# A megakernel layer whose weight work is re-placed: other slots for the w1 and w2 blocks, one w2 sum a step, diagonals spread over steps

## Chip, cores and metric

One Trainium2 chip, eight cores, all running the same program on two batch rows each. The metric is the device time of the slowest core in microseconds, as a median over runs. Engines: PE (TensorE), DVE (VectorE), ACT (ScalarE), POOL (GpSimd), SP (SyncE, which issues the DMAs).

## What is computed

One layer on x of 16 x 2048 x 1024: a layer norm, a low-rank retention attention, and a feed-forward whose two matrices are ternary. Cut to what matters here:

```python
def weight_quant(w):
    scale = 1.0 / jnp.clip(jnp.mean(jnp.abs(w)), 1e-05)
    return jnp.clip(jnp.round(w * scale), -1, 1) / scale
...
h = bit_linear(x, w1)                 # 1024 -> 4096, x and w1 quantised
h = depthwise_conv1d(h, conv_w, conv_b)   # 3 taps along the sequence
h = jax.nn.silu(h)
return bit_linear(h, w2)              # 4096 -> 1024, h and w2 quantised
...
g = _silu(ffn(xn)); x = x + s * g     # s is the attention's result
```

The scale of a matrix is the mean of all its absolute values, so no block of w1 or w2 can be quantised before every block of that matrix has been loaded and summed.

## The kernel before

Each core does its 4096 rows in 16 groups of 256 rows. Time is a written-out list of phases p = -2 to 18 with 16 steps m each; step number k is 16 p + m. In phase p the first product of group p runs (`f1`, L385, hidden pair m of 16, into psA and psB by turns; DVE evicts it in `evict`, L709). The depthwise convolution of group i and pair n runs at step 16 (i + 1) + n + 3 (`cv`, L410): on PE three diagonal matrices a channel block, `diag`, which POOL builds at L1193; ACT's `silu` (L993) empties it, and `magnitudes` (L1026) and DVE's `absmax_h` (L742) gather the row maxima. The second product (`f2`, L424, into psE and psF) of group i starts at step 16 (i + 2) + 8, so the very first one at step 40 (p = 2, m = 8). Attention and norm of group p + 1 and p + 2 fill single steps (`misc` on PE, L361 to L538).

The weights are loaded as 16 blocks of 1 MB each, w1 in 16 and w2 in 16. w1 is summed in phase -1 and quantised in phase 0 (`quant_w(0, j)` at step j - 2 on DVE; blocks 1, 5, 9, 13 are first scaled by ACT in `scale_w`, L908, the other 12, `W1_ALONE`, are done by DVE alone with two instructions, L589 and L587). The raw blocks lie in 19 `slots`: memory that belongs to something later (the rings of h, `diag`, the quantised matrices, g and xres). A slot can be refilled when its block is used up. w2 does not fit beside w1: its 16 blocks are loaded once to be summed (`sum_w2`, L976 on ACT), and 10 of them (`W2_AGAIN`) a second time to be quantised. `W2_FIRST` and `W2_SLOT1` give blocks and slots of the first pass, `W2_SLOT2` the slots of the second, `W2_ORDER` the order in which DVE quantises (`quant_w(1, ...)`); 6 of the 16 (`W2_ALONE`, places 2, 4, 7, 9, 12, 14) are done by DVE alone. SP issues the loads in program order, and each waits until its slot is free: in phase 0 on a w1 block quantised (`w1q`) or a w2 block summed (`ws2`), in the second pass on a w2 block quantised (`w2q`). SP's list also holds the loads of x (L336), each of which waits for four norms on ACT (`xn`).

Before, the w2 sums run at steps 3 to 12 one a step, then two a step at 14, 15 and 16. PE adds them over partitions at step 20 (L478, into psH), DVE makes the mean at step 21 (`mean_w`), ACT scales place j at step 21 + j and DVE quantises it at step 22 + j, in both engines at the head of the step. The second loads stand at steps 23 to 32. POOL builds the 16 diagonals in one row at step 8, right behind `newton` of group 2 (L1137 to L1148: fourteen small instructions whose result ACT's `norm` waits for). After that POOL's list has `right_edge` (L1164, L1167) and `left_edge` (L1178, every odd step of a phase), each of which waits for evictions and lets two convolution steps go.

## Time and profile before

| what | value |
|---|---|
| median of 3 runs (lowest, highest) | 1208.9 us (1208.65, 1210.72) |
| the profiled execution | 1209.13 us |
| its span, first to last instruction, core 4, the slowest | 1207.6 us |
| spans of the eight cores | 1202.7 to 1207.6 us |
| PE busy | 1077.6 us, 89% |
| DVE busy | 968.1 us, 80% |
| ACT busy | 763.8 us, 63% |
| POOL busy | 152.6 us, 13% |
| DMA: mean rate, read from HBM | 81 GB/s, 79.56 MB |

How to read it: the page's 40 slices of 30 us show PE at 9 tenths from the ninth slice to the last but three, and at 1 to 7 tenths in the first seven. The DMA is at 8 or 9 tenths in the first two or three slices only.

### The profile page before, as it was taken

The numbers are of one execution on the slowest core, as the hardware profiler recorded it, in microseconds if no ns is written. First come the engines' busy times: TensorE is split into PE (matmuls) and PEld (weight loads), VectorE is DVE, ScalarE is ACT, GpSimd is POOL, SyncE is SP. The second block draws the span as 40 slices with busy tenths as digits, with TensorE's granted clock in tenths as the row PEclk, the third lists the DMA queues.
The fourth block names the chain that finished last, engine by engine and source line by source line (L and its number), as shares of the span: only waits on it lengthen the run. The fifth ranks groups of instructions, "written<-read, shape, count | busy, mean of one in ns | idle before, by whom it ended". The sixth has DMA issues, their size and how long they took to land.

```text
span 1207.6 us, 24472 instructions; the slowest of 8 cores (1202.7 to 1207.6 us)
## 1 busy us (share of the span) xinstructions
PE 1077.6 (89%) x7878; PEld 753.3 (62%) x7910; DVE 968.1 (80%) x1714; ACT 763.8 (63%) x1251; POOL 152.6 (13%) x389
## 2 busy tenths in 40 slices
PE   1147677899999999999999999999999999999887
PEld 1035466676776777777676767777677676766333
DVE  3768667848889898989888888989898988878873
ACT  4456788666767667675757675767666675636630
POOL 0003820201102020202010110102020200000000
PEclk9998899899999999999999999999999999999999
DMA  8965826211211112121102121211212110011111
GB/s 281 337 226 198 277 101 214 88 36 36 71 36 50 58 36 71 36 71 36 51 21 71 36 71 36 71 36 36 71 36 71 36 36 25 12 36 49 57 65 58
DMA packets 20028, 97.90 MB, mean 81 GB/s; under 512 B 1984, under 2 KB 1984, under 8 KB 14400
## 3 DMA queue, kind: packets, MB, share of 16 engines
q1 hardware_dynamic: 19904, 96.35, 23.4%
q8 instruction: 66, 1.08, 0.4%
q14 instruction: 58, 0.48, 0.1%
HBM read 79.56 MB, written 16.78 MB: 80 GB/s over the span
## 4 chain that ended last, share of the span: by engine, by line
PE 77%; DVE 7%; DMA 4%; issue 4%; POOL 4%; ACT 2%; SPq 1%; DVEq 0%; POOLq 0%; ACTq 0%
PE psE L424 17%; PE psF L424 17%; PE psA L385 16%; PE psB L385 16%; PE psD L410 3%; PE psC L410 3%; DMA sb_raw<-w1r 3%; POOL sb_diag L1193 2%; DMA sb_raw<-w2r 1%; PE psG L471 1%; SPq L287 1%; PE psG L361 1%; PE psH L361 1%; DVE sb_h L775 1%; DVE sb_bst L612 1%
## 5 line engine op out<-in xcount | busy, mean ns | idle before, releaser
L424 PE MATMUL psE<-sb_w2q,sb_h 128*128 128x512 fp8e4 x1024 | 388.0, 379 | 12.3 <-ACT sb_g L1049 6.6
L424 PE MATMUL psF<-sb_w2q,sb_h 128*128 128x512 fp8e4 x1024 | 388.1, 379 | 0.0
L385 PE MATMUL psA<-sb_xqT,sb_w1q 128*128 128x256 bf16 x2048 | 251.9, 278 | 8.0 <-DVE sb_h L709 6.1
L385 PE MATMUL psB<-sb_xqT,sb_w1q 128*128 128x256 bf16 x2048 | 246.2, 274 | 11.6 <-DVE sb_h L709 11.6
L385 PEld LDWEIGHTS psA<-sb_xqT,sb_w1q 128*128 128x128 fp8e4 x2048 | 203.4, 100 | 59.0 <-issue 9.4
L385 PEld LDWEIGHTS psB<-sb_xqT,sb_w1q 128*128 128x128 fp8e4 x2048 | 200.4, 98 | 60.2 <-issue 13.6
L424 PEld LDWEIGHTS psE<-sb_w2q,sb_h 128*128 128x128 f16 x1024 | 100.1, 98 | 114.2 <-issue 17.6
L775 DVE TENSOR_TENSOR sb_h<-sb_h,sb_rb 128x1024 int16<-128x1024 f16 x128 | 156.3, 1221 | 8.5 <-ACT sb_rb L908 3.3
L424 PEld LDWEIGHTS psF<-sb_w2q,sb_h 128*128 128x128 f16 x1024 | 100.1, 98 | 96.8
L730 DVE SCALAR_TENSOR_TENSOR sb_yv<-sb_h,sb_small,sb_yv 128x256 f32<-128x256 f16 x252 | 122.0, 484 | 27.7 <-DVE sb_yv L726 1.8
L908 ACT ACTIVATE sb_yv<-sb_h,sb_small 128x256 f32<-128x256 f16 x252 | 136.1, 589 | 0.0
L709 DVE TENSOR_TENSOR sb_h<-psA,sb_scolb 128x512 f16<-128x512 f32 x128 | 87.9, 687 | 55.5 <-PE psA L385 37.1
L1178 POOL COPY sb_h<-sb_h 128x4 f16<-128x4 f16 x112 | 30.2, 270 | 768.7 <-DVE sb_h L709 768.7
L1026 ACT ACTIVATE sb_absb<-sb_h 128x1024 f16<-128x1024 f16 x112 | 118.4, 1057 | 12.5 <-DVE sb_acc L742 2.9
L726 DVE SCALAR_TENSOR_TENSOR sb_yv<-sb_h,sb_small,sb_yv 128x256 f32<-128x256 f16 x252 | 120.4, 478 | 0.7 <-issue 0.2
L993 ACT ACTIVATE sb_h<-psD,sb_small 128x256 f16<-128x256 f32 x130 | 54.6, 472 | 99.2 <-PE psD L410 98.9
L709 DVE TENSOR_TENSOR sb_h<-psB,sb_scolb 128x512 f16<-128x512 f32 x128 | 87.8, 686 | 32.9 <-PE psB L385 32.8
L993 ACT ACTIVATE sb_h<-psC,sb_small 128x256 f16<-128x256 f32 x130 | 54.4, 470 | 91.7 <-PE psC L410 91.4
L986 ACT ACTIVATE sb_h<-sb_yv 128x512 f16<-128x512 f32 x126 | 79.4, 630 | 34.5 <-DVE sb_yv L730 34.5
L742 DVE TENSOR_TENSOR sb_acc<-sb_acc,sb_absb 128x1024 f16<-128x1024 f16 x112 | 76.6, 684 | 0.0
L1049 ACT ACTIVATE sb_g<-psE,sb_cols 128x512 f32<-128x512 f32 x32 | 22.0, 687 | 65.5 <-PE psF L424 65.5
L410 PE MATMUL psC<-sb_h,sb_diag 128*128 128x256 f16 x390 | 53.5, 272 | 4.3 <-POOL sb_h L1178 3.1
(137 smaller groups left out, 1234.3 us busy)
## 6 DMA issues: line engine op xcount, KB each, us to landing
sb_raw<-w2r SPq DMA_DIRECT2D x26, 1024.0 KB, 6.4
sb_xin<-x SPq DMA_DIRECT2D x16, 1024.0 KB, 5.3
sb_raw<-w1r SPq DMA_DIRECT2D x16, 1024.0 KB, 24.4
sb_xres<-x SPq DMA_DIRECT2D x32, 512.0 KB, 4.1
out<-sb_g SPq DMA_DIRECT2D x32, 512.0 KB, 2.9
sb_wide<-wide SPq DMA_DIRECT2D x1, 1536.0 KB, 14.5
sb_small<-small SPq DMA_DIRECT2D x1, 385.5 KB, 15.7
```

Source lines behind the costliest of these rows:

```text
L385: mm = t.matmul(out=psAB[m % 2][:, cc * 256:(cc + 1) * 256], lhsT=w1q[:, 2 * m + cc, dk, :], rhs=xqT[p % 2][:, dk, :], start=(dk == 0), st ...
L410: mm = t.matmul(out=psCD[q % 2][:, cc * 256:(cc + 1) * 256], lhsT=diag[:, (2 * j + cc) * 3 + kk, :], rhs=ring[i % 3][:, 2 * n + cc, kk + 1 ...
L424: mm = t.matmul(out=bank[:, 0:512], lhsT=ring[i % 3][:, c, 2 + tl * 128: 130 + tl * 128], rhs=w2q[:, c, o:o + 512], start=(c == 0), stop=( ...
L709: v.tensor_tensor(out=ring[p % 3][:, 2 * m:2 * m + 2, 2:GT + 2], in0=psAB[m % 2][:, 0:512].rearrange("p (a q) -> p a q", a=2), in1=scolb[p ...
L726: v.scalar_tensor_tensor(out=y, in0=ring[i % 3][:, c, 1:GT + 1], scalar=convw[:, 3 * c:3 * c + 1], in1=y, op0=ALU.mult, op1=ALU.add).then_ ...
L730: inst = v.scalar_tensor_tensor(out=y, in0=ring[i % 3][:, c, 3:GT + 3], scalar=convw[:, 3 * c + 2:3 * c + 3], in1=y, op0=ALU.mult, op1=ALU ...
L742: v.tensor_tensor(out=acc[:, :, :], in0=acc[:, :, :], in1=absb[:, :, :], op=ALU.max).then_inc(S["acc"], 1)
L775: v.tensor_tensor(out=hv.bitcast(I16), in0=hv, in1=rb.ap().unsqueeze(1).broadcast_to([128, 4, GT]), op=ALU.mult).then_inc(S["qm"], 1)
L908: return s.activation(out=out, in_=in_, func=AF.Identity, **kw)
L986: s.activation(out=ring[i % 3][:, 2 * n:2 * n + 2, 2:GT + 2], in_=yv[q % NYV][:, :, :], func=AF.Silu).then_inc(S["sil"], 1)
L993: inst = s.activation(out=ring[i % 3][:, 2 * n + cc, 2:GT + 2], in_=psCD[q % 2][:, cc * 256:(cc + 1) * 256], func=AF.Silu, bias=convb[:, 2 ...
L1026: s.activation(out=(absb if b else acc)[:, :, :], in_=ring[i % 3][:, 4 * b:4 * b + 4, 2:GT + 2], func=AF.Abs).then_inc(S["abs"], 1)
```

## The change

Four tables change, and with them the places of the w2 work:

- the w1 blocks lie in other slots, so that w2's first pass uses slots 13 and 14 by turns (memory of g and xres) and waits on sums as often as on quantised w1 blocks;
- sum k runs at step k + 1, last in ACT's step; PE adds the sums at step 17, into psE; the mean is made at step 17; scaling is at step 18 + j and quantising at 19 + j, last in the step (places 13 to 15: first in DVE's step); second loads at steps 20 to 29;
- the second pass goes round slots 4, 5, 13 with one use of slot 12, where before its last four loads went to slots 5 and 13 by turns;
- ACT scales w1 blocks four steps ahead and not two; POOL builds diagonal n at step 14 + n; `f2` of the first group waits for all of w2.

```diff
-W1_SLOT = [0, 1, 6, 16, 7, 8, 2, 17, 3, 4, 5, 18, 9, 10, 11, 12]
+W1_SLOT = [0, 1, 9, 16, 10, 4, 11, 17, 5, 12, 6, 18, 7, 2, 3, 8]
-W2_FIRST = [6, 7, 8, 9, 10, 11, 12, 13, 14, 15, 3, 4, 0, 1, 2, 5]
-W2_SLOT1 = [13, 14, 6, 7, 8, 2, 3, 4, 5, 9, 4, 5, 10, 11, 12, 13]
+W2_FIRST = [6, 7, 8, 9, 0, 10, 1, 11, 12, 13, 2, 14, 15, 4, 5, 3]
+W2_SLOT1 = [13, 14, 13, 14, 10, 4, 11, 13, 14, 5, 12, 4, 14, 5, 13, 4]
-W2_SLOT2 = [4, 5, 13, 4, 5, 13, 5, 13, 5, 13]
+W2_SLOT2 = [4, 5, 13, 12, 4, 5, 13, 4, 5, 13]
...
-                if 23 <= t < 33:
-                    k = t - 23
+                if 20 <= t < 30:
+                    k = t - 20
...
             if q == 0:
                 t.wait_ge(S["gate"], 2 * (2 * i + tl))
+                if i == 0 and tl == 0:
+                    t.wait_ge(S["w2q"], 16)
...
-            if m == 4 and p == 1:
+            if m == 1 and p == 1:
                 t.wait_ge(S["ws2"], 16)
-                t.wait_ge(S["te"], 4 * e + 2)
-                t.matmul(out=psH[:, 0:16], lhsT=onem[:, :],
+                t.matmul(out=psE[:, 0:16], lhsT=onem[:, :],
...
-            if p == 1 and m == 0:
-                v.wait_ge(S["ws2"], 7)
+            if p in (0, 1) and m in (0, 7):
+                v.wait_ge(S["w1q"], (15 if m else 14) if p else m // 7 + 1)
             if p == 2 and m in (0, 7):
-                v.wait_ge(S["w2q"], 16 if m else 11)
+                v.wait_ge(S["w2q"], 15 if m else 14)
...
-                j = 16 * p + m - 22
-                if 0 <= j < 16:
+                j = 16 * p + m - 19
+                if 13 <= j < 16:
                     quant_w(1, W2_ORDER[j])
...
-                if p == 1 and m == 5:
-                    mean_w(1, psH, 2)
...
+                if p == 1 and m == 1:
+                    mean_w(1, psE, 2)
+                if 0 <= j < 13:
+                    quant_w(1, W2_ORDER[j])
...
-                        scale_w(0, 1)
-                    if m < 14:
-                        scale_w(0, m + 2)
-                if 3 <= k < 3 + W2_PASS:
-                    sum_w2(k - 3)
-                if 14 <= k < 17:
-                    sum_w2(2 * k - 18)
-                    sum_w2(2 * k - 17)
-                if 0 <= k - 21 < 16:
-                    scale_w(1, W2_ORDER[k - 21])
+                        for j in (1, 2, 3):
+                            scale_w(0, j)
+                    if m < 12:
+                        scale_w(0, m + 4)
...
+                if 0 <= k - 1 < 16:
+                    sum_w2(k - 1)
+                if 0 <= k - 18 < 16:
+                    scale_w(1, W2_ORDER[k - 18])
...
                 if 1 <= p <= NG and m % 2 == 1:
                     left_edge(p - 1, m // 2)
+                n = 16 * p + m - 14
+                if 0 <= n < NP:
+                    if n == 0:
+                        gp.wait_ge(S["w1q"], 16)
+                    j = DIAG.index(n)
+                    gp.tensor_tensor(
+                        out=diag[:, 6 * j:6 * j + 6, :],
...
```

ACT from step 12 of phase 0 to the start of phase 1, before (L976 is a w2 sum, `sb_xn` and `sb_xnb` the norms of group 2, `sb_xqT` and `sb_xnT` the turned inputs that `f1` and the attention of the next phase wait for):

```order
L908 ACTIVATE sb_xqT_80<-psH 128x8x128
L908 ACTIVATE sb_xn_76<-sb_xin,sb_cols 128x1024
L908 ACTIVATE sb_xqT_80<-psG 128x8x128
L908 ACTIVATE sb_xnb<-sb_xin,sb_cols 128x1024
L976 ACTIVATE sb_w2q,sb_sums<-sb_raw_61 128x2048
L976 ACTIVATE sb_w2q,sb_sums<-sb_raw_62 128x2048
L976 ACTIVATE sb_w2q,sb_sums<-sb_raw_67 128x2048
L976 ACTIVATE sb_w2q,sb_sums<-sb_raw_68 128x2048
L976 ACTIVATE sb_w2q,sb_sums<-sb_raw_69 128x2048
L976 ACTIVATE sb_w2q,sb_sums<-sb_raw_70 128x2048
L908 ACTIVATE sb_xnT<-psG 128x8x128
L908 ACTIVATE sb_xnT<-psH 128x8x128
```

The same stretch in the changed kernel:

```order
L908 ACTIVATE sb_xqT_80<-psH 128x8x128
L908 ACTIVATE sb_xn_76<-sb_xin,sb_cols 128x1024
L976 ACTIVATE sb_raw_61,sb_sums<-sb_raw_61 128x2048
L908 ACTIVATE sb_xqT_80<-psG 128x8x128
L908 ACTIVATE sb_xnb<-sb_xin,sb_cols 128x1024
L976 ACTIVATE sb_raw_71,sb_sums<-sb_raw_71 128x2048
L976 ACTIVATE sb_w2q,sb_sums<-sb_raw_62 128x2048
L976 ACTIVATE sb_w2q,sb_sums<-sb_raw_70 128x2048
L976 ACTIVATE sb_w2q,sb_sums<-sb_raw_61 128x2048
L908 ACTIVATE sb_xnT<-psG 128x8x128
L908 ACTIVATE sb_xnT<-psH 128x8x128
L908 ACTIVATE sb_raw_61<-sb_raw_61,sb_cols 128x2048
```

Before, six sums stand in one row between the last norm and `sb_xnT`; in the changed kernel the stretch holds five, one of them among the norms and four in a row (the sixth has moved ahead of the piece), and the first scaling of a w2 block follows `sb_xnT` at once.

POOL from step 8 of phase 0 into phase 1, before (L1193 a diagonal, L1164 and L1167 right edges, L1178 a left edge, L1137 the first of the Newton steps of group 3):

```order
L1164 MEMSET sb_h_44 128x32
L1193 TENSOR_TENSOR sb_diag<-sb_small 128x768 x16
L1167 COPY sb_h_45<-sb_h_44 128x32
L1178 COPY sb_h_44<-sb_h_45 128x4 x4
L1137 TENSOR_TENSOR sb_cols<-sb_cols 128x2
```

And in the changed kernel, from step 17, the first left edge, to the Newton steps (L1176 is the left edge there, L1194 the diagonal, L1135 to L1146 the Newton steps):

```order
L1176 COPY sb_h_44<-sb_h_45 128x4
L1194 TENSOR_TENSOR sb_diag<-sb_small 128x768 x2
L1176 COPY sb_h_44<-sb_h_45 128x4
L1194 TENSOR_TENSOR sb_diag<-sb_small 128x768 x2
L1176 COPY sb_h_44<-sb_h_45 128x4
L1194 TENSOR_TENSOR sb_diag<-sb_small 128x768 x2
L1176 COPY sb_h_44<-sb_h_45 128x4
L1194 TENSOR_TENSOR sb_diag<-sb_small 128x768
L1135 TENSOR_TENSOR sb_cols<-sb_cols 128x2
```

Three diagonals stand ahead of this piece; these seven stand between the left edges, which before followed one another without anything between, and one of them stands right ahead of the Newton steps. The end of the Newton steps in the changed kernel:

```order
L1144 TENSOR_TENSOR sb_cols<-sb_mv,sb_cols 128x2
L1146 TENSOR_SCALAR sb_cols<-sb_cols 128x2
L1194 TENSOR_TENSOR sb_diag<-sb_small 128x768
L1176 COPY sb_h_44<-sb_h_45 128x4
L1194 TENSOR_TENSOR sb_diag<-sb_small 128x768 x2
L1176 COPY sb_h_44<-sb_h_45 128x4
```

One more diagonal stands between the Newton steps and the next left edge, and five more come after it, two of them in this piece.

## Rows read from the trace of the kernel before

**Rows 1.** Windows, core 4: each engine's busy us (instructions), clock, DMA share, GB/s

```profile
151.84:214.48 62.64, 46.13 (x407) 38.69 (x408) 46.11 (x66) 51.84 (x72) 10.90 (x23) 0.94 0.49 166
214.48:232.12 17.64, 15.89 (x129) 13.20 (x130) 13.52 (x29) 12.48 (x25) 0.61 (x3) 0.91 0.30 98
232.12:1180.00 947.88, 934.09 (x6799) 645.01 (x6830) 804.19 (x1490) 608.62 (x1045) 97.33 (x297) 1.00 0.14 47
```

**Rows 2.** Timeline of PE: start, us, instruction, [idle before <-releaser]

```profile
151.84 0.66 PE L369 MATMUL psG<-sb_small,sb_cols 128*128 128x128 f32 x2 [3.71 <-ACT sb_xnT L908]
...
214.48 0.66 PE L369 MATMUL psG<-sb_small,sb_cols 128*128 128x128 f32 x2 [8.76 <-ACT sb_xnT L908]
...
219.72 1.91 PE L385 MATMUL psB<-sb_xqT,sb_w1q 128*128 128x256 bf16 x16
...
232.12 0.38 PE L424 MATMUL psE<-sb_w2q,sb_h 128*128 128x512 fp8e4 x1 [1.75 <-DVE sb_h L781]
```

**Rows 3.** Timeline of ACT, the end of phase 0 and the start of phase 1

```profile
119.12 1.24 ACT L908 ACTIVATE sb_xn<-sb_xin,sb_cols 128x1024 f32<-128x1024 f32 x1 [2.99 <-POOL sb_cols L1148]
...
142.08 1.91 ACT L976 ACTIVATE sb_w2q<-sb_raw 128x2048 fp8e4<-128x2048 f32 x1 [0.87 <-DMA sb_raw<-w2r]
...
147.76 1.91 ACT L976 ACTIVATE sb_w2q<-sb_raw 128x2048 fp8e4<-128x2048 f32 x1 [3.68 <-DMA sb_raw<-w2r]
```

**Rows 4.** Groups of ACT by shape, 119 to 148 us: xcount | busy, mean ns | idle

```profile
L976 ACT ACTIVATE sb_w2q<-sb_raw 128x2048 fp8e4<-128x2048 f32 x6 | 11.4, 1908 | 6.2 <-DMA sb_raw<-w2r 6.1
...
L908 ACT ACTIVATE sb_xqT<-psG 128x1024 bf16<-128x1024 bf16 x1 | 1.0, 1006 | 0.0
```

**Rows 5.** Timeline of SP's queue: issue of x and of the last first-pass block

```profile
134.43 0.39 SPq L336 DMA_DIRECT2D sb_xin<-x  x1
134.90 67.44 SPq L291 DMA_DIRECT2D sb_raw<-w2r  x9
```

**Rows 6.** Chain of waits: start, us, what (a load from its issue to landing)

```profile
212.92 6.62 DMA sb_raw<-w2r
```

**Rows 7.** Waits of DVE, 151.84 to 214.48 us: total, times, longest

```profile
DVE sb_h L709 <- PE psA L385: 9.4, 1, 9.4
DVE sb_w2q L589 <- ACT sb_raw L908: 5.9, 5, 2.5
...
DVE sb_raw L589 <- DMA sb_raw<-w2r: 1.2, 1, 1.2
```

**Rows 8.** Groups of DVE by shape, 160 to 212 us

```profile
L589 DVE TENSOR_SCALAR sb_w2q<-sb_raw 128x2048 fp8e4<-128x2048 int16 x9 | 11.0, 1225 | 6.0 <-ACT sb_raw L908 5.9
L589 DVE TENSOR_SCALAR sb_raw<-sb_raw,sb_cols 128x2048 int16<-128x2048 f32 x5 | 6.4, 1283 | 1.7 <-DMA sb_raw<-w2r 1.2 <-DVE sb_acc L742 0.5
```

**Rows 9.** Timeline of DVE: the mean of w2 at step 21 and what follows it

```profile
160.32 0.16 DVE L657 TENSOR_REDUCE sb_cols<-psH 128x1 f32<-128x16 f32 x1
...
161.25 1.29 DVE L612 BATCH_NORM_STATS2 sb_bst<-sb_xin 128x6 f32<-128x512 f32 x2 [0.24 <-DVE sb_cols L662]
```

**Rows 10.** Timeline of DVE, quantising w1 blocks while POOL builds the diagonals

```profile
122.36 1.93 DVE L589 TENSOR_SCALAR sb_w1q<-sb_raw 128x2048 fp8e4<-128x2048 int16 x1 [3.67 <-ACT sb_raw L908]
...
131.63 2.31 DVE L587 TENSOR_SCALAR sb_w1q<-sb_raw 128x2048 fp8e4<-128x2048 int16 x1
```

**Rows 11.** The diagonals, line L1193, all 16: ns min/median/max

```profile
L1193 POOL TENSOR_TENSOR sb_diag<-sb_small x16: 1463/1470/2451, 118.9 to 145.2; 128x768 f16<-128x768 f32 x16
```

**Rows 12.** Timeline of POOL around the Newton steps of phase 1

```profile
169.66 0.20 POOL L1178 COPY sb_h<-sb_h 128x4 f16<-128x4 f16 x1 [8.92 <-DVE sb_h L709]
...
179.72 0.22 POOL L1148 TENSOR_SCALAR sb_cols<-sb_cols 128x2 f32<-128x2 f32 x1 [0.16 <-POOL sb_cols L1146]
179.87 0.20 POOL L1178 COPY sb_h<-sb_h 128x4 f16<-128x4 f16 x1
```

**Rows 13.** Timelines of ACT and then DVE: a late scaling, and place 15

```profile
209.44 2.00 ACT L908 ACTIVATE sb_raw<-sb_raw,sb_cols 128x2048 int16<-128x2048 f32 x1 [5.42 <-DMA sb_raw<-w2r]
...
221.85 1.23 DVE L589 TENSOR_SCALAR sb_w2q<-sb_raw 128x2048 fp8e4<-128x2048 int16 x1 [1.60 <-ACT sb_raw L908]
```

More of the change, by code:

```diff
@@ L77, in on_pe @@
     return i < FULL or n in T_PAIRS
-W1_SLOT = [0, 1, 6, 16, 7, 8, 2, 17, 3, 4, 5, 18, 9, 10, 11, 12]
+W1_SLOT = [0, 1, 9, 16, 10, 4, 11, 17, 5, 12, 6, 18, 7, 2, 3, 8]
 W1_ACT = [2, 4, 7, 9, 12, 14]
 N_SUM1 = 17
-W2_FIRST = [6, 7, 8, 9, 10, 11, 12, 13, 14, 15, 3, 4, 0, 1, 2, 5]
-W2_SLOT1 = [13, 14, 6, 7, 8, 2, 3, 4, 5, 9, 4, 5, 10, 11, 12, 13]
+W2_FIRST = [6, 7, 8, 9, 0, 10, 1, 11, 12, 13, 2, 14, 15, 4, 5, 3]
+W2_SLOT1 = [13, 14, 13, 14, 10, 4, 11, 13, 14, 5, 12, 4, 14, 5, 13, 4]
 W2_AGAIN = [6, 7, 8, 9, 10, 11, 12, 13, 14, 15]
-W2_SLOT2 = [4, 5, 13, 4, 5, 13, 5, 13, 5, 13]
+W2_SLOT2 = [4, 5, 13, 12, 4, 5, 13, 4, 5, 13]
 W2_ORDER = [3, 0, 4, 5, 1, 2] + W2_AGAIN
-W2_PASS = 10
 W1_ALONE = [0, 2, 3, 4, 6, 7, 8, 10, 11, 12, 14, 15]
@@ L524, in misc @@
                     t.wait_ge(S["sb"], 2 * e)
-                if p == 1:
-                    t.wait_ge(S["w2m"], 1)
                 if p == 2:
@@ L970, in sum_w2 @@
             s.wait_ge(S["raw%d" % sl], loads_of(sl, k + 1))
-            if k >= W2_PASS:
+            if W2_FIRST[k] not in W2_AGAIN:
                 s.wait_ge(S["ws2"], k)
@@ L1157, in right_edge @@
         def right_edge(i):
-            if i == 1:
-                gp.wait_ge(S["ws2"], 7)
+            if i < 2:
+                gp.wait_ge(S["w1q"], 15 if i else 2)
             if first(i):
@@ L1188, in gpsimd_program @@
                     right_edge(0)
-                    gp.wait_ge(S["w1q"], 1 + W1_SLOT.index(8))
-                    gp.wait_ge(S["ws2"], 5)
-                    for n in range(NP):
-                        j = DIAG.index(n)
-                        gp.tensor_tensor(
-                            out=diag[:, 6 * j:6 * j + 6, :],
-                            in0=eyef.unsqueeze(1).broadcast_to([128, 6, 128]),
-                            in1=convw[:, 6 * n:6 * n + 6].unsqueeze(2
-                                ).broadcast_to([128, 6, 128]),
-                            op=ALU.mult).then_inc(S["dg"], 1)
                 if 1 <= p <= NG and m % 2 == 1:
                     left_edge(p - 1, m // 2)
+                n = 16 * p + m - 14
[5 more added lines that the diff above has]
+                        out=diag[:, 6 * j:6 * j + 6, :],
+                        in0=eyef.unsqueeze(1).broadcast_to([128, 6, 128]),
+                        in1=convw[:, 6 * n:6 * n + 6].unsqueeze(2
+                            ).broadcast_to([128, 6, 128]),
+                        op=ALU.mult).then_inc(S["dg"], 1)
                 if m == 7 and 0 <= p + 2 < NG:
```

## Prediction

> **What bounds the kernel now.** I read the windows first. From 232.12 us on PE is busy 934 of 948 us at full clock [rows 1]: nothing that the change moves lies there, and the end of the kernel is the start of that stretch plus a constant. 232.12 is the first matmul of `f2`, step 40 [rows 2]. So the question is how early PE gets to step 40. The 62.6 us before it, from the row transpose (L369) of step 19 to that of step 35, have PE at 46.1, DVE at 46.1 and ACT at 51.8 busy [rows 1]: no engine is full, they wait for each other in turn. The last 17.6 us have PE at 15.9. The PE timeline says where its time goes: 3.7 us ahead of the transpose at 151.84 and 8.8 us ahead of the one at 214.48, both put down to ACT's `sb_xnT`, and 1.75 us ahead of `f2` [rows 2]. ACT was late the first time because its last w2 sum started at 147.76 after 3.7 us of waiting for a block [rows 3]; the second time because a scaling at 209.44 had waited 5.4 us for a second-pass block [rows 13]. Both are waits for a load into a slot that came free late. I follow three terms, with their joints at the two transposes and at `f2`, all against the profiled execution's 1209.1 us (the median is 1208.9, so no correction is made).
>
> **Term A, up to the transpose of step 19.** The head of this is `newton` of group 2, which the change leaves where it is: the norm starts at 119.12 when POOL has ended [rows 3]. From there ACT's list holds, in the new order, four norms of 1.24, two turned copies of 1.0 and seven sums of 1.9 [rows 3, 4]: 5.0 + 2.0 + 13.4 = 20.4, so by its own work ACT is done with the sums at 139.5. But the last block is behind a load of x in SP's list, as before, and that load waits for the fourth norm: 119.1 + 5.0 + 2.0 + three sums 5.7 = 131.8. A load alone takes 6.6 us [rows 6]; the second megabyte of the pair adds 2.8, half of the 5.7 between the sums at 142.08 and 147.76, between which the pair landed [rows 3, 5]. The last block is there at 131.8 + 6.6 + 2.8 = 141.2 and summed at 143.1. The mean's matmul stands now at step 17, and behind it on PE's list are steps 18 and 19: two first products at 1.9 [rows 2] with transposes and evictions between, for which I take 6.3 us (about 1 of it because PE has idled; the granted clock after the long wait at 214 is 0.91 on average [rows 1]). The transpose comes at 149.4 and not 151.84: **A = -2.4**. Bounds: sums by ACT's work alone (-6.0), and the pair taking as long as before, 147.76 - 134.90 = 12.9 us from issue [rows 3, 5], which gives +1.5. What phase 0 itself gains does not count: DVE's wait of 3.7 us for a scaled w1 block [rows 10] goes, since ACT scales four steps ahead and no longer behind the norm that waits for POOL, and `f1` of step 16 can start some 5 us earlier; all of it runs into the wait for the last sum.
>
> **Term B, transpose to transpose, 62.6 us before.** I count DVE. Its work was 46.1 [rows 1]. Places 14 and 15 of w2 come into the stretch (before they were quantised after it): 2.5 for 14, which DVE does alone with one of 1.3 and one of 1.2, and 1.2 for 15 [rows 8]: +3.7. The mean leaves it: 161.25 - 160.32, -0.9 [rows 9]. The diagonals 5 to 15 come beside it. While POOL built them before, DVE's int16 to fp8 instruction took 1.9 to 2.3 us and not 1.2 [rows 10, 8], and a diagonal took 2.45 at its longest and 1.46 at its shortest [rows 11]: each that meets a DVE instruction costs DVE up to 1.1 us and itself 1.0. The floor is nothing, where they fall beside evictions from PSUM and statistics; the ceiling is eleven times 1.1, 12 us. I take 0.5 each, 5.5, since a diagonal starts right behind a left edge, which starts right behind an eviction, and that is where DVE's quantising now stands. The Trainium skill (SBUF — State Buffer, section "SBUF: two separate sides") says of DVE and GpSimd that "The shared pair is an exclusive lock, not a bandwidth split": by it every one of the eleven that meets such an instruction holds it for up to its whole length, and the sum would go towards the ceiling, 6 us later; the rows' 2.3 and 2.45 look like such turn-taking. DVE's work is then 46.1 + 3.7 - 0.9 + 5.5 = 54.4.
>
> Its idle time was 62.6 - 46.1 = 16.5. The wait of 9.4 that ended at step 20 [rows 7] lies with about 5.3 in the stretch; place 0 is now quantised inside it, which leaves 4.1. Waits for scaled blocks and for loads were 5.9 and 1.2 [rows 7]. With three slots in rotation a load has two steps to come, about 2 x 3.9 us (62.6 over 16 steps) against 6.6 for the load [rows 6] and, for places 13 and 15, ACT's scaling of 2.0 [rows 13] as well: short by 0.8 to 1.2 us, so I leave 1.2. The other 4.1 stay, less 0.6 that hung on the mean. Idle 4.1 + 1.2 + 3.5 = 8.8, and the stretch is 63.2: **B = +0.6**. The bounds are -4.9 (diagonals for nothing) and +7.1 (all eleven). Two waits are inside this and cost nothing as long as it is 63 us long. POOL's Newton steps of group 3 took from 169.84 to 179.9, and the left edge behind them let PE's step 27 go [rows 12]; now a diagonal is ahead of them and one behind, 1.5 to 2.5 us each [rows 11], against a start that term A has moved forward by 2.4. That edge comes at about 181 and not 179.87, and ACT's norm and PE's convolution with it; DVE has places 6 and 7 to do meanwhile. SP's load of x at step 30 stands behind the last w2 load and is wanted at step 37 only.
>
> **Term C, transpose of step 35 to `f2`, 17.6 us.** Steps 36 and 37 no longer hold w2 work. Before, the eviction of step 37 waited for place 15, quantised until 221.85 + 1.15 = 223.0 [rows 13], though its product, started at 219.72, was done at about 221.6 [rows 2]; from 223.0 DVE works without a gap to `f2` at 232.12. So **C = -1.4**. At most -1.9 with PE at full clock, at least nothing, if DVE is then late from its evictions of step 35. Slots, the bank of the mean (psE, which nothing uses before step 40) and `f2`'s wait for all of w2 (place 15 is done some 20 us before) cost nothing.
>
> **Sum:** -2.4 + 0.6 - 1.4 = -3.2, from 1209.1 to **1205.9 us**.
>
> **Rivals.** (1) *The blocks' loads were all of it* (18%): the diagonals fall beside evictions, B is near -4.9, and A is better than -2.4: 1209.1 - 2.4 - 4.9 - 1.4 = 1200.4. For it: POOL was idle nearly all of phase 1, 10.9 us busy in 62.6 [rows 1]. Against it: left edges tie each pair of diagonals to the moment after an eviction. (2) *The mean is not ready at step 17* (27%): the pair of loads takes 12.9 us again, A is +1.5, PE stands in step 17 for what it stood in step 19, and the rest is as forecast: 1209.1 + 1.5 + 0.6 - 1.4 = 1209.8, no change. The order of SP's list, x ahead of the last block, speaks for it; that two other blocks were in flight with the pair before speaks against. (3) *POOL and DVE take turns all through steps 19 to 29* (18%): each diagonal costs DVE 1.1 us, B is +7.1 and not +0.6; that is 1205.9 + 6.5 = 1212.4, and up to 2 us more where the two around Newton grow by 1.0 each and PE's step 27 waits for them. From 0.8 us a diagonal the gain is spent (5.5 + 3.2 = 8.7 over eleven); from 1.0 each it is slower by 2.4. The forecast keeps 37%.
>
> **Numbers.** A measurement of this kernel can tell about 0.2%, 2.4 us, from no change. Faster by more: the forecast and rival 1, 55%. Within: rival 2, 27%. Slower: rival 3, 18%. The range takes most of rival 1 and of rival 3: 1199.5 to 1212.0.
>
> **What would show it.** Right: `f2` first at about 229 us; the last w2 sum's end near 143; the transposes near 149.4 and 212.6; no wait above 1.5 us for second-pass blocks on ACT; int16 to fp8 instructions of 2 us and more among those of steps 19 to 29, about half of them. Wrong in A: a last sum near 147. Wrong in B: these instructions all at 1.2, or nearly all at 2.3 with the left edge of step 25 past 183. Wrong altogether: PE with idle time behind `f2`, so that the end does not move with its start.

## The result: slower by about half a per cent

Five runs of the changed kernel have a median of 1214.86 us (four lie between 1214.17 and 1215.56; the fifth, at 1364.89, in which four of the cores show a lower granted clock, is left out of the ratio), beside 1208.9 (1207.99 to 1211.12) before. The ratio is 1.0047, interval 1.0035 to 1.0059: **5.7 us slower**, outside the range given and on the other side of no change than the forecast. The profiled execution took 1215.6 us, with a span of 1214.0 on core 4, the same core as before.

The windows of the changed kernel, core 4, cut at the same instructions as in [rows 1], with phase 0 ahead of them (columns as there):

```profile
73.88:150.93 77.05, 52.66 (x397) 41.87 (x398) 54.76 (x74) 53.93 (x60) 18.57 (x22) 0.84 0.66 213
150.93:220.04 69.11, 49.72 (x408) 40.63 (x406) 52.39 (x65) 53.12 (x75) 29.73 (x34) 0.88 0.51 175
220.04:237.40 17.36, 16.20 (x129) 13.56 (x130) 11.40 (x28) 10.28 (x22) 1.15 (x5) 0.87 0.01 4
237.40:1186.00 948.60, 937.00 (x6828) 645.29 (x6829) 804.60 (x1489) 608.57 (x1045) 97.00 (x297) 1.00 0.14 47
```

The long last stretch is as it was, so the place was read rightly: the end moves with the first matmul of `f2`, which came at 237.40 and not 232.12. It is all in one window, from transpose to transpose: 69.11 us where it was 62.64, 6.5 more, of which the windows around it give 1.2 back. POOL's busy time there went from 10.9 to 29.7 (most of the new 18.8 are the eleven diagonals), DVE's from 46.1 to 52.4, and DVE's idle time (the window less its busy time) *stayed* at 16.7 (16.5 before).

PE's timeline of the changed kernel (as in [rows 2]; line numbers have moved by one or two):

```profile
143.14 0.58 PE L478 MATMUL psE<-sb_sums,sb_small 128*128 128x16 f32 x2 [9.07 <-ACT sb_w2q L976]
143.56 3.57 PE L384 MATMUL psA<-sb_xqT,sb_w1q 128*128 128x256 bf16 x16
146.93 1.06 PE L360 MATMUL psH<-sb_eye_b,sb_xnb 128*128 128x128 bf16 x8
147.78 2.65 PE L384 MATMUL psB<-sb_xqT,sb_w1q 128*128 128x256 bf16 x16
...
150.93 0.38 PE L368 MATMUL psG<-sb_small,sb_cols 128*128 128x128 f32 x2
...
184.51 1.44 PE L409 MATMUL psC<-sb_h,sb_diag 128*128 128x256 f16 x6 [5.13 <-POOL sb_h L1176]
...
220.04 0.66 PE L368 MATMUL psG<-sb_small,sb_cols 128*128 128x128 f32 x2 [5.11 <-DVE sb_cols L585]
...
237.40 0.38 PE L425 MATMUL psE<-sb_w2q,sb_h 128*128 128x512 fp8e4 x1 [1.17 <-DVE sb_h L779]
```

The wait ahead of the transpose of step 19 has become one ahead of the mean's matmul, and is longer (9.07 us). In the middle stands a wait of 5.13 us for POOL's left edge; it was 1.93 before and ended at 180.44. POOL's timeline of the changed kernel shows why that edge was late (compare [rows 12], where `newton` stands right behind the first edge):

```profile
169.78 0.20 POOL L1176 COPY sb_h<-sb_h 128x4 f16<-128x4 f16 x1 [7.64 <-DVE sb_h L707]
169.93 1.98 POOL L1194 TENSOR_TENSOR sb_diag<-sb_small 128x768 f16<-128x768 f32 x1
171.87 1.17 POOL L1135 TENSOR_TENSOR sb_cols<-sb_cols 128x2 f32<-128x2 f32 x1
...
182.35 0.22 POOL L1146 TENSOR_SCALAR sb_cols<-sb_cols 128x2 f32<-128x2 f32 x1 [0.16 <-POOL sb_cols L1144]
182.53 1.47 POOL L1194 TENSOR_TENSOR sb_diag<-sb_small 128x768 f16<-128x768 f32 x1
183.94 0.20 POOL L1176 COPY sb_h<-sb_h 128x4 f16<-128x4 f16 x1
```

From edge to edge it is now 14.16 us and was 10.21: one diagonal ahead of Newton's steps (1.98), one behind (1.47), and some 0.5 because Newton's own steps took 10.7 instead of 10.1. POOL has no idle time between 169.78 and 191.4 but Newton's own gaps of 0.16.

One more wait stands ahead of the second transpose. DVE's timeline of the changed kernel:

```profile
216.23 1.23 DVE L587 TENSOR_SCALAR sb_w2q<-sb_raw 128x2048 fp8e4<-128x2048 int16 x1 [2.29 <-ACT sb_raw L908]
217.37 0.68 DVE L707 TENSOR_TENSOR sb_h<-psA,sb_scolb 128x512 f16<-128x512 f32 x1
217.97 1.21 DVE L625 TENSOR_REDUCE sb_cols<-sb_xn 128x1 f32<-128x1024 f32 x1
...
219.66 0.23 DVE L585 TENSOR_SCALAR sb_cols<-sb_cols 128x2 f32<-128x2 f32 x1
```

The first row is place 15 of w2, late because ACT scaled it late, and ACT because its load was late:

```profile
214.05 2.00 ACT L908 ACTIVATE sb_raw<-sb_raw,sb_cols 128x2048 int16<-128x2048 f32 x1 [4.48 <-DMA sb_raw<-w2r]
```

Behind it stand an eviction, the maximum of x (L625) and the column (L585) that the transpose of step 35 waited 5.11 us for. Before the change, place 15 was quantised *behind* that transpose, at 221.85 [rows 13].

### The profile page after: what moved, and what is told of

The parts are those of the page before. It is cut to its first block, busy times and chain, and to the rows that moved or that the text cites. A ratio compares the mean times of both kernels' runs of the same rounds, so it can differ in the third digit from the quotient of the medians.

```text
span 1214.0 us, 24505 instructions; the slowest of 8 cores (1205.4 to 1214.0 us)
## 1 busy us (share of the span) xinstructions
PE 1086.3 (89%) x7910; PEld 757.4 (62%) x7910; DVE 968.8 (80%) x1714; ACT 764.1 (63%) x1251; POOL 152.2 (13%) x389
## 4 chain that ended last, share of the span: by engine, by line
PE 78%; DVE 7%; DMA 5%; issue 4%; ACT 3%; POOL 2%; SPq 1%; DVEq 0%; POOLq 0%; ACTq 0%
PE psE L425 17%; PE psF L425 17%; PE psA L384 17%; PE psB L384 16%; PE psD L409 3%; PE psC L409 3%; DMA sb_raw<-w1r 3%; DMA sb_raw<-w2r 1%; PE psG L472 1%; PE psH L360 1%; DVE sb_h L773 1%; SPq L286 1%; PE psG L360 1%; DVE sb_raw L587 1%; DVE sb_bst L610 1%
## 5 line engine op out<-in xcount | busy, mean ns | idle before, releaser
L384 PE MATMUL psA<-sb_xqT,sb_w1q 128*128 128x256 bf16 x2048 | 255.1, 280 | 7.2 <-DVE sb_h L707 5.3
L1176 POOL COPY sb_h<-sb_h 128x4 f16<-128x4 f16 x112 | 31.2, 278 | 766.4 <-DVE sb_h L707 766.4
L1026 ACT ACTIVATE sb_absb<-sb_h 128x1024 f16<-128x1024 f16 x112 | 118.4, 1057 | 11.8 <-DVE sb_acc L740 2.5
```

The lines of the kernel that those rows point to most:

```text
L384: mm = t.matmul(out=psAB[m % 2][:, cc * 256:(cc + 1) * 256], lhsT=w1q[:, 2 * m + cc, dk, :], rhs=xqT[p % 2][:, dk, :], start=(dk == 0), st ...
L1026: s.activation(out=(absb if b else acc)[:, :, :], in_=ring[i % 3][:, 4 * b:4 * b + 4, 2:GT + 2], func=AF.Abs).then_inc(S["abs"], 1)
```

## The experiments

The theory after the profile was **the chain**: the two diagonals in POOL's list around Newton delay the left edge of step 25, and with it everything behind. The rival was **the turns**: the diagonals lengthen DVE's instructions all through the stretch, and DVE is what PE waits for. Three more things were open: why term A had brought almost nothing, whether the late place 15 costs anything, and whether a better version exists.

Each kernel was timed in five rounds beside the kernel before. To read them with one eye, this table cuts the profiled execution of each (the slowest core's) at POOL's left edges of steps 23 and 25. *start* is the first matmul of `f1` of step 0, *T19* and *T35* are the row transposes, *E23* and *E25* the left edges; all in us, each worked out as the difference of two starts in a timeline.

| kernel | start to T19 | T19 to E23 | E23 to E25 | E25 to T35 | T35 to `f2` | sum | median of runs | ratio (95%) |
|---|---|---|---|---|---|---|---|---|
| before | 76.79 | 17.82 | 10.21 | 34.61 | 17.64 | 157.07 | 1208.90 | 1 |
| changed | 77.05 | 18.85 | 14.16 | 36.10 | 17.36 | 163.52 | 1214.86 | 1.0047 (1.0035 to 1.0059) |
| control | 75.84 | 18.86 | 14.16 | 36.32 | 17.28 | 162.46 | 1213.41 | 1.0033 (1.0021 to 1.0045) |
| b_spread | 75.32 | 18.93 | 14.46 | 36.05 | 16.94 | 161.70 | 1215.19 | 1.0045 (1.0032 to 1.0058) |
| d_row | 76.65 | 17.43 | 9.40 | 35.47 | 16.91 | 155.86 | 1207.92 | 0.9986 (0.9977 to 0.9995) |
| d_clear | 74.44 | 20.46 | 9.40 | 35.06 | 16.91 | 156.27 | 1210.30 | 1.0000 (0.9991 to 1.0009) |
| x_last | 72.21 | 18.93 | 14.16 | 35.49 | 17.49 | 158.28 | 1209.18 | 0.9996 (0.9987 to 1.0005) |
| d_row_x_last | 76.17 | 17.72 | 9.38 | 34.17 | 16.91 | 154.35 | 1206.76 | 0.9979 (0.9970 to 0.9987) |
| b_x_last | 74.79 | 17.22 | 10.21 | 35.09 | 18.36 | 155.67 | 1206.13 | 0.9969 (0.9957 to 0.9982) |
| split_x_last | 73.90 | 17.47 | 9.40 | 34.36 | 17.59 | 152.72 | 1205.48 | 0.9962 (0.9950 to 0.9975) |
| mean18 | 72.42 | 18.85 | 14.16 | 35.60 | 18.10 | 159.13 | 1210.46 | 1.0006 (0.9997 to 1.0016) |
| split_mean18 | 72.06 | 18.77 | 9.40 | 35.41 | 16.91 | 152.55 | 1203.80 | 0.9950 (0.9936 to 0.9964) |
| late15 | 74.86 | 19.30 | 14.14 | 32.02 | 15.25 | 155.57 | 1210.73 | 0.9985 (0.9976 to 0.9995) |
| best_late15 | 70.72 | 17.24 | 9.41 | 32.60 | 15.24 | 145.21 | 1199.80 | 0.9903 (0.9888 to 0.9917) |

The sums follow the ratios, mostly to within 2 us; the profile is one execution and the median is over several, so a difference of a microsecond in one column is not more than a hint. Kernels were run on more than one chip (the kernel before took 1212.3 beside the last two), so ratios are compared, not medians.

**d_row: the changed kernel with all 16 diagonals in a row again, at step 14.**

```diff
+DIAG_STEP = [14] * NP
...
-                n = 16 * p + m - 14
-                if 0 <= n < NP:
+                for n in range(NP):
+                    if DIAG_STEP[n] != 16 * p + m:
+                        continue
```

> The changed kernel with all 16 diagonals in one row at step 14, where POOL builds them while DVE waits for the last w2 sum. Theory POOL (the diagonals beside the Newton steps of group 3 and beside DVE's quantising are what costs): the left edge of step 25 comes 4 us earlier, near 180, int16 to fp8 instructions of steps 19 to 29 are back at 1.2 us, the stretch between the transposes of steps 19 and 35 shrinks from 69.1 to about 62, and the time is about 7 us below the changed kernel's 1214.9: 1208. Rival ORDER (w2 work last in a step, and the mean at step 17 that holds PE, are what costs): no more than 1.5 us comes back, 1213.5.

1207.9 us, ratio 0.9986: everything the change lost is back, and 1.7 us more. With the diagonals out of it, the rest of the change is a small gain.

**d_clear: spread as in the change, but the diagonals around Newton (numbers 9 and 10) put at step 22 with number 8.**

```diff
+DIAG_STEP = [14, 15, 16, 17, 18, 19, 20, 21, 22, 22, 22, 25, 26, 27, 28, 29]
```

> The changed kernel with diagonals 9 and 10 moved to step 22, where POOL stood idle from 162.1 to 169.8 us, so that nothing stands between the left edges of steps 23 and 25 but the Newton steps; all else, and the number of diagonals beside DVE, as in the changed kernel. If it is the serial chain on POOL (one diagonal of 2.0 ahead, one of 1.5 behind): 3 us or so below the changed kernel, 1212. If it is the taking of turns with DVE: less than 1 us below, 1214. The difference between this run and d_row is then the price of the turns.

1210.3 us, ratio 1.0000. Both numbers that were written down are too high: the chain is worth more than the 3 us of the theory. Its window, and under it that of d_row, transpose to transpose:

```profile
148.90:213.82 64.92, 47.17 (x407) 39.40 (x406) 56.47 (x65) 53.56 (x75) 31.89 (x34) 0.92 0.53 186
```

```profile
150.14:212.44 62.30, 45.43 (x407) 38.31 (x406) 48.10 (x65) 52.68 (x75) 11.66 (x23) 0.97 0.58 194
```

Against d_row, where no diagonal is beside it, DVE is 8.4 us longer at work here (56.47 - 48.10), and only 4.3 longer in the changed kernel (52.39 - 48.10). So d_clear has *twice* the turns of the change, and is still faster by 0.0033 to 0.0047 of the time, 4 to 6 us. The lengthening of DVE's instructions is therefore not the main price. Nor does it show behind the edge: four DVE instructions of 1.9 to 2.5 us stand there in d_clear, and E25 to T35 is 35.06, where d_row without any took 35.47. What is left of the turns is the difference of d_clear and d_row, 0.0014 or 1.7 us; it shows in the column T19 to E23 (20.46 against 17.43), where four diagonals in 7.89 us stand beside the work ahead of the edge.

**b_spread: the kernel before with nothing changed but the diagonals,** one a step from step 14.

```diff
+                n = 16 * p + m - 14
+                if 0 <= n < NP:
+                    if n == 0:
+                        gp.wait_ge(S["w1q"], 1 + W1_SLOT.index(8))
+                        gp.wait_ge(S["ws2"], 5)
+                    j = DIAG.index(n)
```

> The kernel before with one part of the change alone: diagonal n at step 14 + n and not all sixteen at step 8. Theory POOL: the left edge of step 25 is 3 to 4 us late and DVE loses 1 to 3 us to turns with POOL; against that DVE's quantising in phase 0 gets its 3.8 us back, but that runs into the wait for the last sum. So 4 to 6 us slower, 1214. If the spread diagonals cost only together with the earlier w2 work (whose instructions stand beside them from step 19 on and not from step 22): within 2 us of before, 1210.

1215.2 us, ratio 1.0045: the whole loss, in the kernel before. POOL's timeline of it has the same chain, the two diagonals at 1.98 and 1.47 again and Newton's steps at 11.0, with all other work in its old place:

```profile
168.72 0.20 POOL L1178 COPY sb_h<-sb_h 128x4 f16<-128x4 f16 x1 [6.64 <-DVE sb_h L709]
168.86 1.98 POOL L1197 TENSOR_TENSOR sb_diag<-sb_small 128x768 f16<-128x768 f32 x1
170.80 1.17 POOL L1137 TENSOR_TENSOR sb_cols<-sb_cols 128x2 f32<-128x2 f32 x1
...
181.77 1.47 POOL L1197 TENSOR_TENSOR sb_diag<-sb_small 128x768 f16<-128x768 f32 x1
183.18 0.20 POOL L1178 COPY sb_h<-sb_h 128x4 f16<-128x4 f16 x1
```

**control: the changed kernel again,** on the chip of b_spread, b_x_last and split_x_last.

> The changed kernel as it is, beside the kernel before on the chip of the runs of this call: 1.0047 of before, about 1215. If it were near 1.001, the gains of the four runs so far, which were taken against a figure of another session, would be smaller by as much.

1213.4 us, 1.0033, where 1.0047 was expected. The two measurements of the changed kernel put the loss at 4.0 and at 5.7 us; their intervals overlap.

**x_last: the changed kernel with the load of x for group 3 behind the last block of w2 in SP's list.**

```diff
-                if p >= 0 and m == 14 and p + 3 < NG:
+                if p >= 0 and m == (14 if p else 15) and p + 3 < NG:
```

> The changed kernel with the load of x for group 3 behind the load of the last first-pass w2 block on SP's list, not ahead of it. The last sum waited 4.6 us for that block. If the wait for the sum at step 17 still decides the start of phase 1: the sum ends 4.5 us earlier, PE's idle stretch before the mean's matmul shrinks from 9.1 to under 5, and the time is 3 to 4.5 us lower, 1211. If the stretch behind it (POOL's chain at steps 23 to 25, bound by DVE's statistics) is what holds the end: the same head start is there at step 20 and under 1 us of it is left at step 40, 1214.

1209.2 us, 0.9996: better by 0.0037, 4.5 us, against the control. That is the upper end of the 3 to 4.5 us written down. PE's rows for the mean's matmul, in the control and then in x_last:

```profile
141.29 0.58 PE L478 MATMUL psE<-sb_sums,sb_small 128*128 128x16 f32 x2 [8.43 <-ACT sb_w2q L976]
```

```profile
138.01 0.58 PE L478 MATMUL psE<-sb_sums,sb_small 128*128 128x16 f32 x2 [4.85 <-ACT sb_w2q L976]
```

It comes 3.3 us earlier after the start of phase 0 (138.01 - 73.34 against 141.29 - 73.28), the transpose 3.6 earlier, and behind it nothing is given back: a head start at T19 goes through to the end. The block is no longer what the last sum waits for: ACT waited 3.99 us for it in the control, and in x_last starts that sum at 135.86 without a wait.

**d_row_x_last: both edits.**

> Both edits. If the two causes are separate links of one chain, their gains add: 7 + 3.5, about 1204.5, below the kernel before. If the diagonals in a row (24 us from step 14) now end after the sum and hold the first left edge, the second gain is lost: 1208 as d_row.

1206.8 us, 0.9979, 0.0007 better than d_row. They do not add up. The sums are early, but now the 16 diagonals in a row are what step 18 meets: on PE the first convolution of phase 1 (L410, 149.01) had waited 5.73 us for POOL's left edge, and T19 is back at 150.24.

**b_x_last: the same move of the load in the kernel before.**

> The kernel before with the load of x for group 3 behind the load of the last w2 block. The last sum starts at 145 and not at 147.8, the diagonals end at 146.6 and so PE's wait at 151.8 shrinks by 2 to 2.8 us: 1207. If DVE's statistics and the Newton steps of phase 1 absorb it, as the queue of POOL is bound by them and not by the sum: under 1 us, 1209.

1206.1 us, 0.9969. The late load of the last block cost the kernel before 3.8 us; one line gives them back without any of the change.

**split_x_last: x_last with seven diagonals at step 14 and nine at step 17,** clear both of the first edges and of Newton.

```diff
+DIAG_STEP = [14] * 7 + [17] * 9
```

> The changed kernel with x behind the last w2 block and the diagonals in two rows: seven at step 14 and nine at step 17, behind the first left edge. In d_row_x_last the first left edge waited for the whole row and PE stood 5.7 us at 149.0. Here the edge is there at about 137; if that wait was the end of the chain, the transpose of step 19 comes 4 us earlier, near 146, and 2 to 4 us of it are left at the end: 1203.5. If the chain from step 19 on is bound by DVE in any case, 1206 as d_row_x_last.

1205.5 us, 0.9962. The first left edge comes at 133.75 and T19 at 147.38, 2.3 us sooner after the start of phase 0 than in d_row_x_last and not 4; 2.1 us of time are gained. The rival's 1206 is nearer than the theory's 1203.5.

**mean18: the changed kernel with the mean's matmul at step 18 of PE's list** in place of 17, so that ready products stand ahead of the wait.

```diff
-            if m == 1 and p == 1:
+            if m == 2 and p == 1:
```

> The changed kernel with one row of PE moved: the matmul that adds the w2 sums stands in step 18, behind that step's first product and transposes, and not in step 17 ahead of them. The theory on term A is that the 9.1 us wait at step 17 cost twice: the two steps' first products and the transposes, 2.4 us of work at full clock, came after it, and came at a granted clock of 0.61 (7.8 us from the mean's matmul to the transpose of step 19, for which 6.3 was set). Moved, about 3 us of that go, the transpose of step 19 is near 148 and the time near 1211; what stands between step 20 and step 25 may swallow part of it. The rival, that all of the loss is in POOL's list: under 1 us, 1213.

1210.5 us, 1.0006, which is 0.0027 or 3.3 us better than the control. Its PE timeline:

```profile
134.04 1.91 PE L384 MATMUL psA<-sb_xqT,sb_w1q 128*128 128x256 bf16 x16
135.78 0.61 PE L360 MATMUL psH<-sb_eye_b,sb_xnb 128*128 128x128 bf16 x8
142.13 0.58 PE L478 MATMUL psE<-sb_sums,sb_small 128*128 128x16 f32 x2 [5.74 <-ACT sb_w2q L976]
142.55 3.51 PE L384 MATMUL psB<-sb_xqT,sb_w1q 128*128 128x256 bf16 x16
145.90 0.82 PE L409 MATMUL psC<-sb_h,sb_diag 128*128 128x256 f16 x6
146.56 0.38 PE L368 MATMUL psG<-sb_small,sb_cols 128*128 128x128 f32 x2
```

The product of step 18 and its transposes are made ahead of the wait, the product at 1.91 us. From the mean to the transpose it is 4.4 us, where the changed kernel took 7.8.

**split_mean18: split_x_last and mean18 together.**

> The same row moved in split_x_last, where POOL's list no longer holds the chain: 2 to 3 us below its 1205.5, so 1203, if the head start now reaches step 40; 1205 if DVE's work from step 19 to 34 is the bound by then.

1203.8 us, 0.9950: 6.0 us faster than the kernel before. Against split_x_last (0.9962) the moved matmul brings about 1.5 us here, not the 2 to 3 of the theory, and the two intervals overlap. Still the transpose of step 35 waited, so the last two kernels take up place 15.

**late15: the changed kernel with place 15 moved behind the transpose of step 35,** two steps later on ACT and DVE.

```diff
-                if 13 <= j < 16:
+                if 13 <= j < 15:
                     quant_w(1, W2_ORDER[j])
...
                 if 0 <= j < 13:
                     quant_w(1, W2_ORDER[j])
+                if j == 17:
+                    quant_w(1, W2_ORDER[15])
...
-                if 0 <= k - 18 < 16:
+                if 0 <= k - 18 < 15:
                     scale_w(1, W2_ORDER[k - 18])
+                if k == 35:
+                    scale_w(1, W2_ORDER[15])
```

> The changed kernel with the last block of the second pass of w2 (place 15) moved out of the road to the transpose of step 35: ACT scales it at the end of step 35 and not 33, DVE quantises it at the end of step 36 and not at the head of 34. In the changed kernel ACT waited 4.48 us for its load at 214.05, DVE 2.29 us for the scaled block at 216.23, and the eviction, the row's maximum and the transpose (220.04) stand behind it. Theory: that wait is what ends last there, so the transpose comes 2.5 to 3.4 us earlier, the stretch to f2 is 0.6 to 1.2 longer for the quantising that moves into it, and the time falls by about 2 us against the changed kernel: about 1211.5, ratio 1.002. Rival: ACT's list, back to back from the norm at 182.83 on, sets the transpose and the load only fills a gap that is there anyway: no change, 1213.5. Control of the changed kernel: 1213.4.

Ratio 0.9985, against 1.0033 for the control and 1.0047 at first: 0.0048 or more, about 6 us, three times the theory's number, with the diagonals still spread. PE's timeline of it:

```profile
216.09 0.40 PE L368 MATMUL psG<-sb_small,sb_cols 128*128 128x128 f32 x2 [0.47 <-DVE sb_cols L585]
...
231.34 0.38 PE L425 MATMUL psE<-sb_w2q,sb_h 128*128 128x512 fp8e4 x1 [1.17 <-DVE sb_h L779]
```

The wait ahead of the transpose is 0.47 us where it was 5.11. In the table E25 to T35 is 32.0 and not 36.1 to 36.3, 4 us where 2.5 to 3.4 were foreseen. Most of the rest is in the last stretch: it should have grown by the quantising that moves into it, and shrank by 2 us, to 15.25. PE no longer comes to it out of a long wait, and its granted clock there is 1.00 where the changed kernel has 0.87.

**best_late15: split_mean18 with the same move.**

> The same move of place 15 in the best version so far (seven diagonals at step 14 and nine at 17, the load of x behind the last block, the mean's matmul at step 18), which took 1203.8. DVE waited 1.79 us there for the scaled place 15, ahead of the transpose of step 35. Theory (the load's wait ends last): 1 to 2 us faster, about 1202.2, ratio 0.9937. Rival (ACT's list sets it): 1203.8, no change.

Ratio 0.9903 (0.9888 to 0.9917): 11.8 us faster than the kernel before, the best version found. The move of place 15 brings 0.0047 here too, 5.7 us where 1 to 2 were written down.

## Why the prediction was wrong

**What bounds the kernel: right.** The end moved with `f2` (+5.28 us there, +6.4 at the end of the span), and PE was as busy behind it as before.

**Term A, -2.4: came out at -0.9, or +0.3** counted from the start of phase 0 (77.05 against 76.79), which itself was 1.2 earlier in this execution: what it did bring is no gain of this stretch. Its main step held: the last sum was to start at 141.2 and end at 143.1. ACT's and SP's timelines of the changed kernel:

```profile
129.05 1.24 ACT L908 ACTIVATE sb_xnb<-sb_xin,sb_cols 128x1024 bf16<-128x1024 f32 x1
...
140.99 1.91 ACT L976 ACTIVATE sb_w2q<-sb_raw 128x2048 fp8e4<-128x2048 f32 x1 [4.63 <-DMA sb_raw<-w2r]
```

```profile
130.35 0.38 SPq L335 DMA_DIRECT2D sb_xin<-x  x1
130.82 76.46 SPq L290 DMA_DIRECT2D sb_raw<-w2r  x11
```

The fourth norm ends at 130.29, x is issued at 130.35, the last block at 130.82, and 10.2 us later it can be summed (9.4 was forecast). Mis-sized was the road from there to the transpose, 7.8 us and not 6.3. "Two first products at 1.9" were 3.57 and 2.65: the wait of 9.07 us ahead of them left PE at a low clock, which one row of the windows shows (the clock is 0.61 of full speed, so most of it at the lower level, 1.2 GHz):

```profile
143.14:150.93 7.79, 7.79 (x48) 6.19 (x49) 3.20 (x9) 3.61 (x3) 0.00 (x0) 0.61 0.01 2
```

mean18 tests that: with one product and its transposes ahead of the wait, the road is 3.4 us shorter, and 3.3 us of time are back. The prediction had seen the clock (it put 1 us on it) and not asked whether the mean's matmul need stand in front of work that was ready. (Its bound of +1.5 holds only if the last block is issued 0.5 us behind x [rows 5]; from 131.8 us, where its own -2.4 starts, 12.9 us give +1.1.) Rival 2 named the order of SP's list, for the right reason and with the wrong reach: the load was not as late as in the kernel before, but x_last and b_x_last show that its place is worth 4 us in both.

**Term B, +0.6: came out at +6.5.** Two steps failed in it. d_row separates them: without diagonals beside DVE the sum was -4.9, and d_row's stretch is 62.30, which is **-0.3**; the diagonals were to add 5.5, and the changed kernel has **6.8** more than d_row.

*The idle time.* "Waits for scaled blocks and for loads" were to leave 1.2 us. For scaled blocks alone they were 8.4 on DVE, more than the 5.9 of before [rows 7], as the waits of the changed kernel show for 150.93 to 220.04 (total, times, longest):

```profile
DVE sb_w2q L587 <- ACT sb_raw L908: 8.4, 4, 2.8
DVE sb_s L806 <- PE psG L536: 3.7, 1, 3.7
```

This is the larger error, 4.6 of the 5.9 us, and "no wait above 1.5 us for second-pass blocks on ACT" missed with it, at 4.48. Comparing the time a load needs with two mean steps of 3.9 us says nothing of the last one: place 12, whose slot place 15 takes, was done only at 206.9 (205.66 + 1.23), because DVE had waited for scaled blocks at 196.87 and 201.52, which ACT, busy from its norm at 182.83 on but for one gap of 2.4 us, could not give sooner. DVE's rows of it:

```profile
201.52 1.23 DVE L587 TENSOR_SCALAR sb_w2q<-sb_raw 128x2048 fp8e4<-128x2048 int16 x1 [2.83 <-ACT sb_raw L908]
...
205.66 1.23 DVE L585 TENSOR_SCALAR sb_w2q<-sb_raw 128x2048 fp8e4<-128x2048 int16 x1
```

The prediction counted place 15 as 1.2 us of work that comes into the stretch. It did not ask what stands behind it in DVE's list, where it had been moved from behind the transpose to ahead of it. late15 shows that about 6 us hung on this, with what it does to the stretch behind. They are a gain that did not come and not a loss against the kernel before, where another late scaling stood in the same place: d_row, with place 15 ahead of the transpose, is no slower than that kernel.

*POOL's chain.* The sentence that failed is that the two waits there "are inside this and cost nothing as long as it is 63 us long". The left edge was to come at about 181 and came at 183.94. Of the 2.9 us, 2.5 are that the chain started at 169.78, where a start moved forward by the 2.4 of term A would have been 167.3: term A brought 0.9 of it, and the first steps took 1.0 longer (18.85 against 17.82). Newton's longer steps are 0.5. But even 181 was not free. In the table, E25 to T35 is 34.2 to 36.3 us in every kernel but the last two, whatever was moved ahead of the edge and though the edge itself lies between 173.6 and 183.9 (in the kernel before a scaling at 209.44 stands in it [rows 13], in the changed one that at 214.05), and 32.0 and 32.6 where no scaling waits there. So, within the 2 us by which the column differs, a microsecond on that edge is one on the end. "DVE has places 6 and 7 to do meanwhile" was true and beside the point, since ACT stood 3.1 us for Newton's result and PE 5.13 us for the edge; DVE then waited 3.7 us for PE.

**The turns** were to be 5.5 us in DVE's work and 12 in rival 3. DVE's work itself was well counted: 48.9 without them, where d_row has 48.10. The changed kernel has 52.39, so they were 4.3. The four large instructions of DVE that grew:

```profile
160.74 2.49 DVE L587 TENSOR_SCALAR sb_raw<-sb_raw,sb_cols 128x2048 int16<-128x2048 f32 x1
...
171.18 1.81 DVE L587 TENSOR_SCALAR sb_raw<-sb_raw,sb_cols 128x2048 int16<-128x2048 f32 x1 [0.60 <-DVE sb_acc L740]
...
187.78 2.31 DVE L587 TENSOR_SCALAR sb_w2q<-sb_raw 128x2048 fp8e4<-128x2048 int16 x1 [0.24 <-DVE sb_acc L740]
190.62 1.89 DVE L587 TENSOR_SCALAR sb_raw<-sb_raw,sb_cols 128x2048 int16<-128x2048 f32 x1
```

Alone they are 1.28 and 1.23 [rows 8]. A meeting costs up to 1.2 us, as the rows had said, but about half of the int16 to fp8 ones were to be long, and one of sixteen was. The rule of the Trainium skill that the prediction weighed (SBUF — State Buffer, "SBUF: two separate sides", an exclusive lock) fits the meetings of this trace, none of which cost DVE more than 1.2 us beside a diagonal of 1.47; its reading as a sum over eleven was not borne out, since most diagonals fell elsewhere. Rival 3 had the direction, and in its last clause the mechanism, the two diagonals around Newton; it put "up to 2 us" on what was most of the diagonals' cost, and its 6.5 on turns that did not come. Of its sign, instructions nearly all at 2.3 with the left edge of step 25 past 183, only the edge came.

**Term C, -1.4: came out at -0.3.** The wait of step 37 for place 15 is gone, but PE came out of an idle stretch of 5.11 us at a granted clock of 0.87 over the 17.36 us, where it was 0.91 [rows 1]: the first product behind T35 took 2.99 us instead of 1.91. Where PE waited less ahead of it, it is shorter: 16.91 in d_row after a wait of 3.29, 15.25 in late15 after one of 0.47. At a granted clock of 1.00 (late15) the stretch is 2.4 us shorter than before, more than the -1.9 that the prediction gave as the most.

**The sum.** 1214.9 is 9.0 us above the forecast: 1.5 in A, 5.9 in B, 1.1 in C, and the rest behind `f2`. The two steps of B that failed are the idle time for blocks, put at 1.2 us, and the diagonals around Newton, said to cost nothing. Against the kernel before, the second alone is the loss: with these two out of the way no loss is left (d_clear, 1.0000), and the spread diagonals alone bring the whole of it (b_spread, 1.0045).

**Not settled** is whether the changed kernel's 1.0047 and 1.0033 differ by more than noise, and why the runs of d_clear lie in two groups, near 1208 and near 1211; its profiled execution is of the lower one, which is why its sum in the table is better than its ratio. Nor was it tried to leave one diagonal only ahead of Newton or only behind, so the split of the chain's cost into 2.0 and 1.5 rests on the timelines. That place 15 holds T35 through its late load is shown by moving it away; that an earlier load in its old place would do the same was not tried.

## What to carry to other kernels

On an engine that works its list in order, a low busy share says nothing of what a moved instruction costs: ask for each what stands behind it in that list and who waits for that (POOL was idle five sixths of this stretch before the change, and two diagonals around one chain cost 4 to 6 us; place 15, standing ahead of the hand-over that ends the stretch, kept back 6). Put ready work ahead of a wait, and urgent loads ahead of those that wait for something else: each of these moves, a line, was worth 3 to 4.5 us by itself, and less beside the others (0.8 us for the load of x on top of d_row, 1.5 for the mean's matmul on top of split_x_last). Where engines wait for each other in turn, find the late hand-over and count from there, and don't add up work and idle time of one engine.

## What the runs showed of the hardware

POOL's Newton steps are fourteen operations on 128x2 values. In the changed kernel's timeline some take 0.20 us and some 1.17 to 1.23, the same instruction by turns:

```profile
174.88 1.23 POOL L1142 TENSOR_TENSOR sb_cols<-sb_cols 128x2 f32<-128x2 f32 x1
...
177.71 0.20 POOL L1142 TENSOR_TENSOR sb_cols<-sb_cols 128x2 f32<-128x2 f32 x1
```

DVE's timeline at the same time:

```profile
174.84 1.22 DVE L587 TENSOR_SCALAR sb_w2q<-sb_raw 128x2048 fp8e4<-128x2048 int16 x1
175.97 0.68 DVE L707 TENSOR_TENSOR sb_h<-psB,sb_scolb 128x512 f16<-128x512 f32 x1
...
177.75 1.23 DVE L587 TENSOR_SCALAR sb_w2q<-sb_raw 128x2048 fp8e4<-128x2048 int16 x1 [0.24 <-DVE sb_acc L740]
```

The long step at 174.88 ends at 176.11, just behind DVE's instruction that ends at 176.06; the steps of 0.20 at 176.25 and 176.59 fall beside the eviction and what follows it, which read PSUM; the one of 0.20 at 177.71 starts just ahead of DVE's next quantising (177.75); the step behind it, at 178.05, takes 0.98 and ends at 179.03, where that quantising ends at 178.98. All six steps of this chain that take 0.98 us or more end within 0.1 us of the end of a quantising of DVE. At 0.2 each with gaps of 0.16 the chain would be 5.0 us (an estimate from these rows); it took 10.7 here, 10.1 in the kernel before, and 9.4 is the whole way from edge to edge in d_row and d_clear. So a diagonal of 1.5 us is not the dearest thing on POOL: a tiny operation that meets a large one of DVE costs nearly as much, and there are fourteen in a row.

After 5 to 9 us of idling PE's next product of 16 matmuls took 3.5 to 3.6 us where it takes 1.91, in three places (143.56 and 186.06 in the changed kernel, 142.55 in mean18). From 186.06 to 189.47 the granted clock is 0.50 of full speed, the lower level of 1.2 GHz. So such a wait on PE cost its own length and about 1.7 us more in the first product alone; behind a wait of 2.41 us (175.07 in the changed kernel) the product took 1.91.
